# A recurrent layer and a mixture of experts on one core: first unit half a round earlier, one unit fewer, y rows scaled by ScalarE

## The diff under test

- Unit 0 runs in the third and fourth quarters of round 8 (before: first and second of round 9), and every later unit half a round earlier. 27 units run in rounds instead of 26.
- The first part of the table is made at the end of round 7 and the start of round 8 instead of in round 8.
- The kernel runs 71 units instead of 72. The rows that unit 71 stored to `y_sorted` are filled with zeros by one DMA.
- The rows of y are scaled by ScalarE in two operations of 128 columns, instead of by VectorE in one of 256.
- The output bias enters PSUM as one product with two rows instead of two products with one.
- The places in the order where groups are squared, finished and stored are set anew; the statistics of group 14 come in turn 71, ahead of the last y rows' copy, and the powers of the seventh pair come earlier on GpSimd.

```diff
--- before.py
+++ after.py
@@ -71,20 +71,22 @@
     MT = 2 * NTOK // UR + E
+    MU = MT - 1
     XB, YB, WB, PACK = 6, 2, 3, 4
-    R0, UPR = 9, 2
+    R0, UPR = 8, 2
+    AHEAD_OF = UPR * R0 + 1
     LAST = 6
         assert FIRST[f + 1] <= 4 * COUNTED[f] - 7 and FIRST[f + 1] % PACK == 0
-        assert UPR * (COUNTED[f + 1] + 6 - R0) <= FIRST[f + 1]
+        assert UPR * (COUNTED[f + 1] + 6) - AHEAD_OF <= FIRST[f + 1]
@@ -96,12 +98,12 @@
-    SQUARES_AT = (50, 52, 54, 56, 58, 62, 67)
-    FINISH_AT = (58, 60, 62, 64, 66, 69)
+    SQUARES_AT = (50, 52, 54, 56, 58, 62, 65)
+    FINISH_AT = (57, 59, 61, 63, 65, 67, 69)
     TAILS_AT = 28
-    OUT_AT = (64, 66, 68, 70, 74, 77)
+    OUT_AT = (63, 65, 67, 69, 71, 73, 76)
     ALONE_MIX = (10, 12, 14, 15)
-    POWERS = {9: (0, 1), 10: (2, 3), 11: (4,), 13: (5,), NG - 1: (6,)}
+    POWERS = {9: (0, 1), 10: (2, 3), 11: (4,), 13: (5,), 14: (6,)}
...
@@ -153,9 +156,9 @@
         a_col = sb("a_col", [P, 1])
-        bo_row = sb("bo_row", [1, D])
-        bo_parts = sb("bo_parts", [1, 2, D], F32R)
-        ones_r = sb("ones_r", [1, P], F32R)
+        bo_row, bo_low = sb("bo_row", [2, D]), sb("bo_low", [2, D])
+        bo_high, bo_parts = sb("bo_high", [2, D], F32R), sb("bo_parts", [2, 1, D], F32R)
+        ones_r = sb("ones_r", [2, P], F32R)
         BwT, WoT = sb("BwT", [P, P]), sb("WoT", [P, P])
@@ -289,7 +292,7 @@
-            return not isinstance(n, int) or 0 <= n < MT
+            return not isinstance(n, int) or 0 <= n < MU
@@ -338,7 +341,8 @@
-            return UPR * (c - R0) + q // 2 if c >= R0 else None
+            n = UPR * c + q // 2 - AHEAD_OF
+            return n if n >= 0 else None
@@ -347,8 +351,8 @@
-        TURNS = MT + 2
-        FIRST_ALONE = UPR * (NG + LAST - R0)
+        TURNS = MU + 2
+        FIRST_ALONE = UPR * (NG + LAST) - AHEAD_OF
...
@@ -468,7 +472,7 @@
             sp.wait_ge(w_t, NW)
-            for n in range(MT):
+            for n in range(MU):
                 if n >= XB:
@@ -480,8 +484,11 @@
                     store_out(OUT_AT.index(n))
-            for n in range(MT, MT + XB):
+            for n in range(MU, MU + XB):
                 store_rows(n - XB)
+                if n == MU + XB - 1:
+                    sp.dma_start(y_sorted[ROWS - UR:ROWS, :].rearrange("(p a) d -> p (a d)", a=2), zero[:, 0:2 * D]
+                                 ).then_inc(y_st[MU % YB], 16)
                 if n in OUT_AT:
@@ -606,7 +613,6 @@
                     powers(g - 1)
-            powers(NG - 1)
             for g in (NG - 2, NG - 1):
...
@@ -699,7 +705,7 @@
                     t_x(0)
-                if n < MT and n % PACK == 0:
+                if n < MU and n % PACK == 0:
                     for j, e in enumerate(experts_of(pe, n // PACK)):
@@ -778,14 +784,14 @@
                         ln1(AHEAD + m - 2, m % 2)
+                if table_at(c - 1) == 0:
+                    table_rows(0)
                 turn(turn_of(c, 0), 0)
                     wait_for(pe, o_n, GT * (c - 2))
-                    for h in range(2):
-                        pe.matmul(tiles4(ps, 3 - u), ones_r[:], bo_parts[:, h:h + 1, :].broadcast_to([1, GT, D]),
-                                  start=h == 0, stop=False)
+                    pe.matmul(tiles4(ps, 3 - u), ones_r[:], bo_parts[:].broadcast_to([2, GT, D]), start=True, stop=False)
                     for k in range(GT):
...
@@ -827,7 +833,7 @@
                               start=True, stop=True).then_inc(cn_mm, 1)
-                if table_at(c - 1) is not None and table_at(c - 1) < NF - 1:
+                if table_at(c - 1) is not None and 0 < table_at(c - 1) < NF - 1:
                     table_rows(table_at(c - 1))
...
@@ -905,6 +911,15 @@
                     act.copy(xeT_hi[:, n % 2, :], ps[:, x_bank(n), 0:UR]).then_inc(xe_hi, 1)
+
+            def y_copy(n):
+                if unit_exists(n):
+                    act.wait_ge(y_mm, n + 1)
+                    wait_for(act, y_st[n % YB], 16 * (n // YB))
+                    for a in range(2):
+                        last = act.activation(y_out[:, n % YB, a * D:(a + 1) * D], ps[:, y_bank(n), a * D:(a + 1) * D],
+                                              ACT.Copy, scale=xe[:, n % XB, a, PROB:PROB + 1])
+                    last.then_inc(y_ok, 1)
@@ -940,8 +955,9 @@
                             xe_high(0)
-                            part_high(0)
                         if part == 0:
+                            if half == 0:
+                                y_copy(n - 2)
                             part_high(2 * n + half + 1)
@@ -1004,6 +1020,8 @@
                 step(4)
+                if c == R0:
+                    part_high(0)
                 step(5)
@@ -1039,7 +1057,8 @@
-            for n in range(FIRST_ALONE, MT):
+            for n in range(FIRST_ALONE, TURNS):
+                y_copy(n - 2)
                 xe_high(n + 1)
@@ -1048,9 +1067,10 @@
                         squares(2 * SQUARES_AT.index(n - i) + i)
-
-            for g in range(2 * len(SQUARES_AT), NG):
-                squares(g)
+                if n == MU - 1:
+                    squares(NG - 2)
+
+            squares(NG - 1)
@@ -1098,11 +1118,15 @@
             dve.tensor_copy(gateT[:], ps[:, 0, 2 * P:2 * P + E]).then_inc(prep_c, 1)
-            dve.tensor_copy(ones_r[:], ones_f[0:1, :]).then_inc(bo_ok, 1)
-            dve.tensor_copy(bo_parts[:, 0, :], bo_row[:]).then_inc(bo_ok, 1)
+            dve.tensor_copy(ones_r[:], ones_f[0:2, :]).then_inc(bo_ok, 1)
+            dve.tensor_copy(bo_high[:], bo_row[:]).then_inc(bo_ok, 1)
             dve.wait_ge(bo_ok, 2)
-            dve.tensor_tensor(bo_parts[:, 1, :], bo_row[:], bo_parts[:, 0, :].bitcast(F32),
-                              ALU.subtract).then_inc(bo_ok, 1)
+            dve.tensor_tensor(bo_low[:], bo_row[:], bo_high[:].bitcast(F32), ALU.subtract).then_inc(bo_ok, 1)
+            dve.wait_ge(bo_ok, 3)
+            dve.tensor_scalar(bo_low[:], bo_low[:], ident[0:2, 1:2], None, ALU.mult).then_inc(bo_ok, 1)
+            dve.wait_ge(bo_ok, 4)
+            dve.scalar_tensor_tensor(out=bo_parts[:, 0, :], in0=bo_high[:].bitcast(F32), scalar=ident[0:2, 0:1],
+                                     in1=bo_low[:], op0=ALU.mult, op1=ALU.add).then_inc(bo_ok, 1)
             ln1_bias(AHEAD - 1, 1)
@@ -1138,15 +1162,6 @@
                                       ALU.subtract).then_inc(part_lo, 1)
-
-            def y_copy(n):
-                if unit_exists(n):
-                    dve.wait_ge(y_mm, n + 1)
-                    wait_for(dve, y_st[n % YB], 16 * (n // YB))
-                    dve.tensor_tensor(y_out[:, n % YB, :].rearrange("p (a d) -> p a d", a=2),
-                                      ps[:, y_bank(n), 0:2 * D].rearrange("p (a d) -> p a d", a=2),
-                                      xe[:, n % XB, :, PROB:PROB + 1].broadcast_to([P, 2, D]), ALU.mult
-                                      ).then_inc(y_ok, 1)
@@ -1240,10 +1255,7 @@
                             xe_low(0)
-                            part_low(0)
-                        if part == 0 and half == 0:
-                            y_copy(n - 2)
-                        elif part == 1:
+                        if part == 1:
                             part_low(2 * n + half + 1)
@@ -1417,6 +1429,8 @@
                 step(5)
+                if c == R0:
+                    part_low(0)
                 ranked()
@@ -1439,12 +1453,16 @@
                 step(12)
+                if table_at(c) == 0:
+                    table_holds(0, STEPS_OF[0])
                 step(13)
                 step(15)
+                if table_at(c) == 0:
+                    table_made(0)
                 x1_stats(0)
@@ -1510,9 +1528,24 @@
+            def spread_one(g):
+                dve.bn_stats(fst[:, g, :], H[:, GT * g, :]).then_inc(f_st, 1)
+                dve.wait_ge(f_st, g + 1)
+                dve.bn_aggr(fmv[:, g, :], fst[:, g, :]).then_inc(f_mv, 1)
+                dve.wait_ge(f_mv, g + 1)
+                dve.tensor_scalar(fv[:, GT * g:GT * g + 1], fmv[:, g, 1:2], EPS, None, ALU.add).then_inc(f_ve, 1)
+                dve.wait_ge(f_sq, (GT - 1) * (g + 1))
+                dve.tensor_scalar(fv[:, GT * g + 1:GT * (g + 1)], sq[:, GT * g + 1:GT * (g + 1)], 1.0 / D, EPS,
+                                  ALU.mult, ALU.add).then_inc(f_ve, 1)
+
+            def finish_one(g):
+                dve.wait_ge(f_rs, NG // 2 + g - NG + 2)
+                for j in range(GT * g, GT * (g + 1)):
+                    dve.scalar_tensor_tensor(out=H[:, j, :], in0=H[:, j, :], scalar=fr[:, j:j + 1], in1=X[:, j, :],
+                                             op0=ALU.mult, op1=ALU.add).then_inc(f_ok, 1)
+
             for n in range(FIRST_ALONE, TURNS):
                 k = n - FIRST_ALONE
-                y_copy(n - 2)
                 xe_low(n + 1)
@@ -1533,26 +1566,10 @@
                         finish(b, (2 * (n - at), 2 * (n - at) + 1))
-
-            def spread_one(g):
```

(31 more changed lines are left out.)

## The computation

```python
def attn(x):                       # x: (32, 256, 128)
    Bx = einsum('bsi,ni->bsn', x, B_w)
    state = tanh(exp(-min(A, 10)) * state + Bx_t)      # for each of 256 steps
    return einsum('bsn,on->bso', states, Wo) + bo

def moe(x):                        # x_flat: (8192, 128)
    top_v, top_i = top_k(x_flat @ gate_w.T, 2)         # 8 experts
    probs = softmax(top_v)
    for each expert e:
        hidden = silu(x_flat @ wg[e].T) * (x_flat @ wu[e].T)       # 512 wide
        acc += combine[e][:, None] * (hidden @ wd[e].T)
    return acc

x = x + layernorm(attn(layernorm(x)))
x = x + layernorm(moe(layernorm(x)))
```

## Where the time went without the edit

| what | value |
|---|---|
| time, median of 3 runs | 582.68 us (580.28 to 584.36) |
| profiled execution, its time | 580.63 us |
| profiled execution, its span | 578.7 us |
| PE busy | 492.5 us (85%) |
| DVE busy | 456.3 us (79%) |
| ACT busy | 347.0 us (60%) |
| POOL busy | 337.8 us (58%) |
| mean granted TensorE clock | 0.941 of full speed |

### Its profile

The page is one execution under the profiler, slowest core; times in us unless marked ns, Lnnn a source line. Parts: engine busy times, 40 slices in busy tenths (PEclk is TensorE's granted clock), DMA queues, the critical chain, the costliest instruction groups (busy, mean ns, idle before and its releaser), DMA issues.

```text
span 578.7 us, 14359 instructions
## 1 busy us (share of the span) xinstructions
PE 492.5 (85%) x3794; PEld 453.6 (78%) x3794; DVE 456.3 (79%) x1807; ACT 347.0 (60%) x979; POOL 337.8 (58%) x342
## 2 busy tenths in 40 slices
PE   1577777649888898789999989999999999899892
PEld 1255555538777787789999989989999999899891
DVE  4698668767889889799888787777677787988885
ACT  2699878656667676566654445545545566555541
POOL 4233237773556655467767105777877747757762
PEclk9988978757989999889999999999999999999997
DMA  9605546565735654366878733333433323245434
GB/s 196 140 2 181 165 122 220 178 223 189 257 137 203 216 188 158 114 220 225 279 263 291 220 115 97 105 89 95 112 88 104 104 66 101 76 142 143 115 97 136
DMA packets 65601, 89.32 MB, mean 154 GB/s; under 512 B 8937, under 2 KB 39922, under 8 KB 65522
## 3 DMA queue, kind: packets, MB, share of 16 engines
q1 hardware_dynamic: 57330, 71.55, 39.6%
q0 software_dynamic: 8192, 16.86, 10.1%
HBM read 28.52 MB, written 59.85 MB: 153 GB/s over the span
## 4 chain that ended last, share of the span: by engine, by line
PE 51%; DVE 23%; ACT 12%; issue 8%; POOL 2%; DVEq 1%; ACTq 1%; POOLq 0%
PE ps L689 15%; PE ps L661 10%; PE ps L663 9%; PE ps L662 9%; DVE w_lo L1139 4%; DVE drive L1216 4%; ACT hid L929 2%; ACT act_m L901 2%; PE ps L650 2%; ACT w_hi L922 2%; DVE hidT L1115 2%; PE ps L790 2%; DVE X L1294 1%; ACT tmp L980 1%; POOL x_sorted L552 1%
## 5 line engine op out<-in xcount | busy, mean ns | idle before, releaser
L661 PE MATMUL ps<-xeT_hi,w_hi 128*128 128x256 f32 x576 | 179.1, 311 | 27.7 <-DVE w_lo L1139 13.4
L552 POOL DMA_INDIRECT x_sorted<-xr,pos x128 | 130.2, 1018 | 58.8 <-issue 34.5
L663 PE MATMUL ps<-xeT_hi,w_lo 128*128 128x256 f32 x576 | 164.3, 285 | 0.0
L662 PE MATMUL ps<-xeT_lo,w_hi 128*128 128x256 f32 x576 | 164.1, 285 | 0.0
L689 PE MATMUL ps<-Wd,hidT 128*128 x1152 | 154.3, 277 | 0.2
L689 PEld LDWEIGHTS ps<-Wd,hidT 128*128 128x128 f32 x1152 | 142.2, 193 | 1.8 <-issue 0.9
L661 PEld LDWEIGHTS ps<-xeT_hi,w_hi 128*128 128x128 f32 x576 | 111.0, 193 | 32.7 <-issue 23.0
L901 ACT ACTIVATE act_m<-ps 128x512 f32<-128x512 f32 x144 | 85.7, 595 | 76.3 <-PE ps L663 74.6
L1115 DVE TENSOR_TENSOR hidT<-act_m,ps 128x512 f32<-128x512 f32 x144 | 98.4, 683 | 39.7 <-ACT act_m L901 33.1
L1139 DVE TENSOR_TENSOR w_lo<-W,w_hi 128x512 fp32r<-128x512 f32 x144 | 108.2, 751 | 23.3 <-ACT w_hi L922 18.9
L662 PEld LDWEIGHTS ps<-xeT_lo,w_hi 128*128 128x128 f32 x576 | 111.2, 193 | 0.0
(11 more groups left out here) (160 smaller groups left out, 716.3 us busy)
## 6 DMA issues: line engine op xcount, KB each, us to landing
y_sorted<-zero SPq DMA_DIRECT2D x64, 512.0 KB, 4.7
stage_in<-x_sorted SPq DMA_DIRECT2D x72, 129.0 KB
y_sorted<-y_out SPq DMA_DIRECT2D x72, 128.0 KB
X<-in_L_attn_x_dram SPq DMA_DIRECT2D x16, 256.0 KB, 7.3
out_dram<-H SPq DMA_DIRECT2D x32, 128.0 KB
stage_in<-in_L_ffn_wg_dram SPq DMA_DIRECT2D x8, 256.0 KB
stage_in<-in_L_ffn_wu_dram SPq DMA_DIRECT2D x8, 256.0 KB
stage_in<-in_L_ffn_wd_dram SPq DMA_DIRECT2D x8, 256.0 KB
```

Of the source, the lines that this page charges most:

```text
L552: pool.indirect_dma_start(out=x_sorted, out_offset=bass.IndirectOffsetOnAxis(ap=pos[:, w, GT * g + k:GT * g + k + 1], axis=0), in_=xr[:, g ...
L661: pe.matmul(acc, hi, xeT_hi[:, m // 2 % 2, :], start=True, stop=False)
L662: pe.matmul(acc, hi, xeT_lo[:, m // 2 % 2, :], start=False, stop=False)
L663: last = pe.matmul(acc, lo, xeT_hi[:, m // 2 % 2, :], start=False, stop=True)
```

## Timing with the edit

Slower: a run takes 1.9% more time than it did.

The changed kernel takes 594.29 us (median of 4 runs, 593.04 to 596.5) beside 581.71 us for the kernel before on the same chip: a ratio of 1.0193, 95% interval 1.0156 to 1.0231. It is slower by about 2%, where 574.7 us had been forecast.

What follows compares the result with a forecast made beforehand. TensorE was taken to set the pace from the rounds' end to the last down projection. From 582.7 us, 16 us of gains came off and 8 us for the y copy on ScalarE were added: 574.7 us, range 567 to 583.

Steps and rivals of the forecast that it cites:

- the price of the y copy: Lone units and rounds: y copy on ScalarE costs 7 us over 44 lone units plus 1 us in the rounds' chain.
- the gains of the rest: Lone stretch, round 8, end and bias: everything except the y copy's move saves together about 16 us.
- the wait per lone unit: Lone units: cast moves by 0.2 to 0.5 us, TensorE waits 0 to 0.3, taken as 0.15 in each of 44.
- a slack of about 0.15 us: Lone unit: about 0.15 us left between second weights' low part and its product, once the signal is paid.
- the price in the rounds: Rounds' chain: the y copy on ScalarE costs 1 us more there.
- Two units fewer in the lone stretch: Lone stretch: one unit dropped, one moved into round 8, 44 stay alone; 2 x 4.87 = 9.7 us go.
- the use of round 8: Round 8: grows about 3 us, gets back most of TensorE's 6.3 us idle; 2 us net gained.
- the new end: Tail: group 14's spread and finish and last finish pair no longer behind last y copy; about 3 us gained.
- the single bias product: Rounds: saves at most half a us in each, most of it unseen; 1 us.
- the earlier start: Half idle round 8: takes one unit from the lone stretch, 4.87 us there, and 2 us net in round 8.
- the dropped unit: Lone stretch: one unit fewer to run, at 4.87 us per unit.
- Its 4.87 us: Stretch from 343 to 567 us: 46 units take 224 / 46 = 4.87 us each.

## Looking back

### Why the prediction was wrong

The main cause of the slower time is the y copy on ScalarE. With the copy alone put back on VectorE the changed kernel took 582.3 us beside 584.1 for the kernel before (ratio 0.9963); with the copy moved to ScalarE in the kernel before (and with it only the squares of one group at the end), the time was 595.2 us (1.0179). The change as a whole measured 1.0193.

Two steps of the prediction failed. It was 20 us too fast. Some 5 us of these lie in the price of the y copy: 8 us were counted, 13 measured. The other 14 lie in the gains of the rest: 16 us were counted, 2 measured.

**The copy: the wait per lone unit was rightly sized.** The prediction took 0.2 to 0.35 us for each unhidden copy, a slack of about 0.15 us ahead of the product of the second low weights, and 0.15 us of waiting in each of 44 units. The copies took 0.36 us each, 0.62 for the pair, moved the cast by 0.30 us, and the median lone unit went from 4.88 to 5.00 us: 0.12 us each, some 5 us in all. When the same two copies were put later in the turn, where ScalarE waits for the gate product anyway, the lone unit was back at 4.88 us. So it was their place ahead of the x cast that cost, and not their work.

**The copy: the step that failed is that it took the price as the same in every unit.** GpSimd's adds (1.28 us) slow the low part of the weights when they meet it; a low part that met one of GpSimd's gathers alone took 0.76 us at most in the lone stretch. In the kernel before, one add between units 30 and 60 made a unit of 6.4 us and two made units of 5.5, the others being hidden; the adds' starts lay 11.2 to 12.0 us apart. In the changed kernel the second weights' low part of every second unit from 39 to 51 met an add 0.3 us after its start and took 2.13 instead of 0.69 us, and seven units took 6.44 us instead of 5.00. That makes 7 x 1.44 = 10 us, against 1.5 + 2 x 0.6 = 2.7 us before. So one such meeting costs about the same before and after; it became frequent.

My reading of why each add met it in the same place: 5.00 + 6.44 us is GpSimd's own period, 11.44 us, so a stalled pair of units ends in step with the next add. With units of 4.88 us the pair takes 4.88 + 6.39 = 11.27 us, and the next add slips. In the kernel before it starts 0.74 us after the low part of the second weights, which has just ended, and stretches the other low part of the turn, whose product comes 0.95 us after its end:

```profile
394.00 0.69 DVE L1139 TENSOR_TENSOR w_lo<-W,w_hi 128x512 fp32r<-128x512 f32 x1 [0.21 <-ACT w_hi L922]
...
394.74 1.30 POOL L589 TENSOR_TENSOR H<-H,tmp 128x512 f32<-128x512 f32 x1
...
395.21 1.39 DVE L1139 TENSOR_TENSOR w_lo<-W,w_hi 128x512 fp32r<-128x512 f32 x1
...
397.55 0.36 PE L661 MATMUL ps<-xeT_hi,w_hi 128*128 128x256 f32 x1
```

The runs are in keeping with this (every kernel with the copies ahead of the cast has the alternation, none of the others has), but none tried it alone. From unit 30 to unit 60 the changed kernel took 162.1 us and the kernel before 149.0; with the copies later in the turn it was 151.7 us.

The Trainium skill, GPSIMD Engine Reference, section 1 "Specifications", says that the SBUF interfaces are shared with VectorE, with contention for VectorE's instructions that have two SBUF inputs. The trace agrees: the low part reads weights and high part from SBUF and goes from 0.69 to as much as 2.17 us in the changed kernel, while the product with the up projection, which reads one input from PSUM, never took over 0.69 us in 142 times, three of them beside an add.

**The copy: the price in the rounds was somewhat too small.** The prediction put 1 us on it. From the ninth tanh of round 9, beside which the first copy stands, to the last tanh the changed kernel took 116.4 us, and 114.8 with y back on VectorE: 1.6 us. In the kernel before, the copies on ScalarE alone made the way from the start of round 10 to the last tanh 111.4 us instead of 106.5, 4.9 us more. The rest of the distance at the last tanh (3.5 and 6.1 us between the executions) lay ahead of the first copy. My reading is that ScalarE's 0.62 us stand between two steps of the recurrence and the 0.42 us that VectorE saves do not make up for them. Why it was more in the kernel before stays open; there TensorE's granted clock from 128 to 180 us was also lower in the execution with the copies on ScalarE, 0.78 against 0.86 of full speed.

**The gains: most of the 16 us did not come, the larger of the two failures.** Two units fewer in the lone stretch were to give 9.7 us, the use of round 8 another 2, the new end 3 and the single bias product 1. Without the copy's move the rest of the change gained 0.37%, 2 us. The failed step is that each gain was taken to reach the end of the kernel: SyncE's stores took back what the earlier start gave, and GpSimd's gathers part of what the dropped unit and the new end gave.

- The earlier start did its part up to the end of the rounds: with y on VectorE unit 26 started its SiLU at 324.1 us instead of 330.4. Round 8 grew by 6.6 us (about 3 had been counted), and round 9 became 5.0 us shorter. Then the units ran ahead of SyncE, which issues its list in order: it stood 8.6 us before the zero stores behind the experts' last rows until the last scatter was done (3.0 us in the kernel before), the y store behind them came late, and the y copy and everything behind it waited. One unit took 11.65 us where others there take about 6.2. The changed kernel shows the same, first on SyncE, then on ScalarE, then on TensorE:

```profile
330.74 1.45 SPq L436 DMA_DIRECT2D x_sorted<-zero  x2
...
334.90 1.11 SPq L463 DMA_DIRECT2D y_sorted<-y_out  x1
...
340.88 0.62 ACT L920 ACTIVATE y_out<-ps,stage_in 128x128 f32<-128x128 f32 x2 [6.82 <-DMA y_sorted<-y_out]
...
341.87 1.65 PE L695 MATMUL ps<-Wd,hidT 128*128 x8 [3.88 <-ACT y_out L920]
```

  With the eight zero stores moved behind those y stores the long unit went, and the time was 576.8 us beside 584.6 (ratio 0.9893): 4 us of the gain that the prediction had counted.
- The tail behind the last unit gained nothing. It was to end 3 us sooner, as the statistics and the last finish no longer stand behind the last y copy. From the last unit's SiLU to the end it took 17.3 us before, 17.2 us in the changed kernel and 18.5 with y on VectorE. GpSimd's last gather of rows now ends it:

```profile
582.41 0.95 POOL L588 DMA_INDIRECT tmp<-y_sorted,pos  x1 [0.30 <-issue]
...
585.00 0.69 DVE L1576 TENSOR_TENSOR H<-H,tmp 128x512 f32<-128x512 f32 x1 [3.77 <-DMA tmp<-y_sorted,pos]
```

  VectorE stands 3.77 us before the last group's sum until the gathered rows land. Before, the last gather was issued at 563.7 us, ahead of the last down projection's end at 567.5, and hidden. The first of the last group's eight gathers started 6.9 us ahead of the last unit's SiLU (561.4 us); in the changed kernel it starts only 2.5 us ahead of it (575.9 us). The kernel before, then the changed one:

```profile
554.58 0.95 POOL L581 DMA_INDIRECT H<-y_sorted,pos  x1 [2.21 <-DMA y_sorted<-y_out]
...
573.41 1.00 POOL L588 DMA_INDIRECT H<-y_sorted,pos  x1 [0.89 <-issue]
```

  In the kernel before the profile shows its wait for a y store. In seven of the eight kernels profiled it starts 2.6 to 2.7 us after the y store of unit 67 was issued, in the eighth later. So these gathers follow unit 67, and a unit dropped behind unit 67 uncovers them. From the SiLU of unit 67 to the end it took 37.5 us before, 34.4 with y on VectorE and 32.8 in the changed kernel: dropped unit and new end together gave 3 to 5 us there, where 4.9 and 3 had been counted.
- With y on VectorE and the zero stores moved, the fastest of these kernels, unit 26 is 5.4 us ahead of the kernel before and unit 60 only 1.0 us. Of the 4.4 us between, 1.9 go up to unit 30 and 2.4 in units 58 and 59; from unit 30 to unit 58 both take 139 us. In units 58 and 59 VectorE's finishing operations (four, 1.1 us) stand one turn earlier than before, ahead of the y copy and the low part. That these are the cause was not tried. Nor was what the single bias product and the dropped unit are worth by themselves.
- One reading behind the gains was wrong without harm: the prediction divided the 224 us from 343 to 567 us by 46 units, but 44 units (28 to 71) run there, 5.09 us each on average. Its 4.87 us is the time of the median lone unit (4.88) by luck.

### What to carry to other kernels

When work moves from one engine to another, look up what stands behind it in the new engine's list and how much slack that chain has at its end: 0.62 us on an engine busy 60% of the time cost 11 to 13 us here, and in most lone units the same work a few instructions later cost nothing that shows. A loop that becomes a tenth of a us longer can also meet a third engine's periodic work more often, and that can cost more than the shift itself: 10 us here against 5. And starting a stage earlier helps only as far as the in-order engine that feeds and empties it (here SyncE's stores) and the engine that works off its results (here GpSimd's gathers) can follow.

### What the runs showed of the hardware that was not expected

One GpSimd add of 1.28 us stretched a VectorE subtraction of two SBUF inputs from 0.69 to 2.13 us, by more than its own length, when it started 0.3 us into it; the add itself stayed at 1.27 to 1.29 us in these seven cases. A scaled copy of 128x128 from PSUM took ScalarE 0.36 us, and a pair 0.62 us, against 0.42 us for VectorE's single operation on both halves.
